# Two graph layers over a 4096 x 4096 adjacency: weights turned on TensorE, four feature buffers, earlier first masks, a shared last step

## What was changed

- The weights' attention columns are no longer made by DVE products with rows that PE had spread. PE turns both weight matrices, DVE copies them out, and three small PE products give the columns and the constants. The attention vectors and biases are loaded as columns, one number in each partition, two of them on SP between the loads of x.
- The weighted features g32 have four buffers, not two.
- The first four masks are converted at groups 2 to 5 of the preparation (before: 4 to 7), turned at groups 3 to 6 (before: 5 to 7 and after the loop), and stored at the last but one group.
- In the last two steps of layer 1, ACT widens one quarter and DVE three. The last step's masks are stored in two halves, one by ACT and one by DVE, and the last aggregation comes before the first weighted product of layer 2. Some small work between is put elsewhere.

The diff, cut to its core:

```diff
-        g32 = [prep(21, 512 * n, [GROUP, D]) for n in range(2)]
+        g32 = [prep(tile, 512 * n, [GROUP, D]) for tile in (21, 18) for n in range(2)]
+        wT = prep(23, 0, [2 * D])
+        w_ps, wa_ps = banks[:, 0, 0:2 * D], banks[:, 1, 0:6]
+        def by_act(k):
+            return (0, 2) if k < STEPS - 2 else (0,)
+        def by_dve(k):
+            return tuple(n for n in range(4) if n not in by_act(k))
+        def half_store(copy, h):
+            g, c, first = GROUPS - 1, QUARTERS - 1, GROUP * (GROUPS - 1) + 2 * h
+            return copy(store[:, first:first + 2, c * QW:(c + 1) * QW].bitcast(U16),
+                        turned[:, (STEPS - 1) % 2, 2 * h:2 * h + 2].rearrange("p t q l -> p t (q l)").bitcast(U16))
...
 SP, among the four loads of x:
+                if g < 2:
+                    sp.dma_start(a_cols[:, g:g + 1], w_att.rearrange("(s d o) -> s d o", s=2, o=1)[g]
+                                 ).then_inc(a_landed, 16)
...
 ACT:
-            act.dma_start(row_in[:, 0:2 * D], w_att.rearrange("(o d) -> o d", o=1)).then_inc(w1_landed, 16)
-            act.dma_start(row_in[:, 2 * D:4 * D], a_gat.rearrange("d o -> o d")).then_inc(w1_landed, 16)
             act.dma_start(w1[:, 0:D], w_gat).then_inc(w_landed, 16)
+            for s in range(2):
+                act.dma_start(a_cols[:, 2 + s:3 + s], a_gat.rearrange("(s d) o -> s d o", s=2)[s]).then_inc(a_landed, 16)
+            act.dma_start(b_col[:, :], b_fc.rearrange("(d o) -> d o", o=1)).then_inc(a_landed, 16)
+            act.dma_start(b_att_sb[:, :], b_att.to_broadcast([P, 1])).then_inc(a_landed, 16)
...
-                if p >= 2:
-                    act.wait_ge(feat_ready, p - 1)
+                if p >= 4:
+                    act.wait_ge(feat_ready, p - 3)
...
                 first_part(p)
-            store_masks(0)
+                if p == PREPS - 2:
+                    store_masks(0)
...
-                widen(k - 1, 0)
-                widen(k - 1, 2)
+                for n in by_act(k - 1):
+                    widen(k - 1, n)
...
+                if k < STEPS - 1:
+                    store_masks(k)
+                elif k == STEPS - 1:
+                    grow_out(1)
+                    act.wait_ge(mask_turned, first_of[k] + 2)
+                    half_store(nc.scalar.copy, 0).then_inc(stored, 1)
+                    grow_out(2)
...
+                    excess_part(0, 0, 0)
+                    grow_out(3)
...
+            act.wait_ge(converted, emptied[3])
+            features(0, 0)
+            grow_out(4)
...
 DVE:
             def first_weights():
                 dve.wait_ge(w_landed, 16 * 2)
-                dve.wait_ge(rows_spread, 1)
-                link(nc.vector.tensor_tensor(w_prod, att_row, ... , ALU.mult))
-                nc.vector.tensor_reduce(wcat[:, D - 1:D + 1], w_prod, AX.X, ALU.add)
...
+                dve.wait_ge(w_turned, 1)
+                nc.vector.tensor_copy(wT, w_ps).then_inc(wT_ready, 1)
...
+                dve.wait_ge(a_landed, 16 * 6)
+                dve.wait_ge(wa_done, 1)
+                nc.vector.tensor_copy(wcat[:, D - 1:D + 3], wa_ps[:, 0:4]).then_inc(w0_ready, 1)
...
-            constants()
             for p in range(PREPS):
                 weigh(p)
                 if p == 1:
                     second_weights()
-                if p >= GROUP:
-                    convert(p - GROUP)
+                if 2 <= p < 2 + GROUP:
+                    convert(p - 2)
...
+                if k == STEPS - 1:
+                    dve.wait_ge(mask_turned, len(plan))
+                    half_store(nc.vector.tensor_copy, 1).then_inc(stored_dve, 1)
...
 PE:
-            pe.wait_ge(w1_landed, 16 * 4)
-            nc.tensor.matmul(banks[:, 0, :], ones[0:1, :], row_in[:, 0:4 * D], start=True, stop=True)
-            nc.tensor.matmul(banks[:, 1, 0:D + 1], ones[0:1, :], row_in[:, 4 * D:5 * D + 1], start=True, stop=True)
-            nc.tensor.matmul(b_col_ps, row_in[:, 4 * D:5 * D], ones[0:1, 0:1], start=True, stop=True
-                             ).then_inc(rows_spread, 1)
+            pe.wait_ge(w_landed, 16 * 2)
+            nc.tensor.transpose(w_ps[:, 0:D], w0, ident[:, :])
+            nc.tensor.transpose(w_ps[:, D:2 * D], w1[:, 0:D], ident[:, :]).then_inc(w_turned, 1)
             turn_x(0)
+            pe.wait_ge(wT_ready, 1)
+            pe.wait_ge(a_landed, 16 * 6)
+            nc.tensor.matmul(wa_ps[:, 0:2], wT[:, 0:D], a_cols[:, 0:2], start=True, stop=True)
+            nc.tensor.matmul(wa_ps[:, 2:4], wT[:, D:2 * D], a_cols[:, 2:4], start=True, stop=True)
+            nc.tensor.matmul(wa_ps[:, 4:6], b_col[:, :].to_broadcast([P, P]), a_cols[:, 0:2], start=True, stop=True
+                             ).then_inc(wa_done, 1)
             turn_x(1)
...
-                if p > GROUP:
-                    turn_masks(p - GROUP - 1)
-            turn_masks(GROUP - 1)
+                if 3 <= p < 3 + GROUP:
+                    turn_masks(p - 3)
...
-            pe.wait_ge(feats_ready, 1)
-            pe.wait_ge(stored, STEPS - 1)
-            weighted(0, 0, 0)
             for n in range(4):
                 aggregate(STEPS - 1, n)
+            pe.wait_ge(feats_ready, 1)
+            pe.wait_ge(grown, 4)
+            weighted(0, 0, 0)
             pe.wait_ge(stored, STEPS)
+            pe.wait_ge(stored_dve, 1)
             weighted(0, 0, 1)
```

More of the change, by code:

```diff
@@ L112, in fast_path @@
         minus1, one = sb("minus1", [P, 1], F32), sb("one", [P, 1], F32)
-        b_col, row_mean = sb("b_col", [P, 1], F32), sb("row_mean", [P, 1], F32)
+        b_col, row_mean, b_att_sb = (sb(n, [P, 1], F32) for n in ("b_col", "row_mean", "b_att_sb"))
+        a_cols = sb("a_cols", [P, 4], F32)
         dconst, w1sd, a_sum = sb("dconst", [P, 4], F32), sb("w1sd", [P, 4], F32), sb("a_sum", [P, 2], F32)
@@ L146, in fast_path @@
         xT = [prep(20, 512 * n, [GROUP * P]) for n in range(2)]
-        g32 = [prep(21, 512 * n, [GROUP, D]) for n in range(2)]
+        g32 = [prep(tile, 512 * n, [GROUP, D]) for tile in (21, 18) for n in range(2)]
         w0, w1 = prep(22, 0, [D]), prep(22, 128, [D + 4])
[L149 to L153, removed]
+        wcat, last_rep, bias_last, ones = (prep(22, n, [w]) for n, w in ((384, COLS), (640, P), (768, D), (896, P)))
+        wT = prep(23, 0, [2 * D])
+        w_ps, wa_ps = banks[:, 0, 0:2 * D], banks[:, 1, 0:6]
         plan = pieces()
         first_of = [GROUP * k for k in range(STEPS + 1)]
+        emptied = [max(i for i, p in enumerate(plan) if p[2] == n) + 1 for n in range(4)]
         def landing(i):
@@ L177, in fast_path @@
             "ident_ready", "ident16_ready", "consts_ready", "pool_step", "warm_ready"))
-        prep_step, w0_ready, w1sd_ready, w_made, back_ready, dconst_ready, rows_spread, bias_out = (sem(n) for n in (
-            "prep_step", "w0_ready", "w1sd_ready", "w_made", "back_ready", "dconst_ready", "rows_spread", "bias_out"))
+        prep_step, w0_ready, w1sd_ready, w_made, back_ready, dconst_ready, w_turned, wT_ready, wa_done = (sem(n) for n in (
+            "prep_step", "w0_ready", "w1sd_ready", "w_made", "back_ready", "dconst_ready", "w_turned", "wT_ready", "wa_done"))
         x_turned, xT_ready, h_ready, e_ready, e_held, g_ready, hi_ready, feat_ready = (sem(n) for n in (
             "x_turned", "xT_ready", "h_ready", "e_ready", "e_held", "g_ready", "hi_ready", "feat_ready"))
-        converted, mask_turned, stored, grown_act, grown_dve, ring_used = (sem(n) for n in (
-            "converted", "mask_turned", "stored", "grown_act", "grown_dve", "ring_used"))
+        converted, mask_turned, stored, stored_dve, grown_act, grown_dve, ring_used = (sem(n) for n in (
+            "converted", "mask_turned", "stored", "stored_dve", "grown_act", "grown_dve", "ring_used"))
         sums_out, fin_ready, fin_read, fin_step, var1_ready, pool_root, rstd1_ready = (sem(n) for n in (
@@ L207, in ring_slot, with grown_count @@
             return ring1[:, n, :].rearrange("p (b t l) -> p b t l", b=2, t=GROUP)
+        def by_act(k):
+            return (0, 2) if k < STEPS - 2 else (0,)
+        def by_dve(k):
+            return tuple(n for n in range(4) if n not in by_act(k))
+        def grown_count(k, n):
+            mine = by_act if n in by_act(k) else by_dve
+            return sum(len(mine(i)) for i in range(k)) + mine(k).index(n) + 1
+        def half_store(copy, h):
+            g, c, first = GROUPS - 1, QUARTERS - 1, GROUP * (GROUPS - 1) + 2 * h
+            return copy(store[:, first:first + 2, c * QW:(c + 1) * QW].bitcast(U16),
+                        turned[:, (STEPS - 1) % 2, 2 * h:2 * h + 2].rearrange("p t q l -> p t (q l)").bitcast(U16))
         def half(k, h):
@@ L269, in _ @@
             nc.gpsimd.memset(one[:, :], 1.0).then_inc(consts_ready, 1)
-            pool.wait_ge(consts_ready, 5)
+            nc.gpsimd.memset(bias_last, 0.0).then_inc(consts_ready, 1)
+            pool.wait_ge(consts_ready, 6)
             def last_part(p):
```

(100 more changed lines are left out.)

32 lines of the change are left out of this document (6 added, 26 removed).

## The program it belongs to

```python
def _L0_gnn_ref(X, A, W_fc, b_fc, w_att, b_att):
    H = X @ W_fc + b_fc
    s_src, s_dst = H @ w_att[:d], H @ w_att[d:]
    scores = s_src[:, None] + s_dst[None, :] + b_att
    alpha = softmax(where(A > 0, scores, -1e9), axis=1)
    return alpha @ H

def _L1_gnn_ref(x, adj, W, a):
    h = x @ W
    e = leaky_relu(h @ a[:D, 0][:, None] + (h @ a[D:, 0])[None, :], 0.01)   # condensed
    return elu(softmax(where(adj > 0, e, -1e12), axis=1) @ h)

x = _layernorm(x + _L0_gnn_ref(x, adj, ...))
x = _layernorm(x + _L1_gnn_ref(x, adj, ...))
```

## Where the time went without the edit

| what | value |
|---|---|
| median of 3 runs | 468.76 us (467.96 to 470.11) |
| the profiled execution | 469.58 us, span 467.6 us |
| PE / DVE / ACT / POOL busy | 417.3 / 342.8 / 337.6 / 105.7 us |
| chain that ended last | PE 65%, DVE 13%, ACT 10%, POOL 6%, issue 3%, DMA 2% |
| moved from HBM | 69.34 MB |
| layer 1 PE group (L873) / layer 2 (L915, L935) | 128.6 / 139.9 and 85.8 us busy |

### Its profile

The page is one execution under the profiler, slowest core; times in us unless marked ns, Lnnn a source line. Parts: engine busy times, 40 slices in busy tenths (PEclk is TensorE's granted clock), DMA queues, the critical chain, the costliest instruction groups (busy, mean ns, idle before and its releaser), DMA issues.

```text
span 467.6 us, 5770 instructions
## 1 busy us (share of the span) xinstructions
PE 417.3 (89%) x1804; PEld 257.7 (55%) x1804; DVE 342.8 (73%) x621; ACT 337.6 (72%) x410; POOL 105.7 (23%) x146
## 2 busy tenths in 40 slices
PE   3949999999999998969999999999999999989920
PEld 2847877878787786835444444444444444434420
DVE  1598878989898896727677666766785888887563
ACT  2447788888888988588679787787787666675352
POOL 1350002112020211010330000000003866669222
PEclk9987999999999999989999999999999999999975
DMA  8959999999997979500000000000000000000002
GB/s 289 409 175 337 406 409 407 408 410 407 407 409 276 381 286 347 189 0 1 0 0 1 0 0 0 0 0 0 0 1 0 0 23 24 22 22 24 0 1 69
DMA packets 23043, 71.78 MB, mean 154 GB/s; under 512 B 2277, under 2 KB 6632, under 8 KB 23016
## 3 DMA queue, kind: packets, MB, share of 16 engines
q1 hardware_dynamic: 22864, 71.38, 40.1%
q10 hardware_dynamic: 152, 0.07, 0.1%
HBM read 69.34 MB, written 2.10 MB: 153 GB/s over the span
## 4 chain that ended last, share of the span: by engine, by line
PE 65%; DVE 13%; ACT 10%; POOL 6%; issue 3%; DMA 2%; ACTq 0%; DVEq 0%; POOLq 0%
PE banks L915 26%; PE banks L873 23%; PE banks L935 7%; PE banks L860 5%; DVE ring L685 5%; POOL y L308 3%; DVE mask L542 2%; ACT ring L417 2%; ACT y L445 2%; ACT ring L380 2%; ACT ring L448 2%; DMA adj_sb<-in_adj 1%; DVE stats L723 1%; PE banks L847 1%; PE banks L888 1%
## 5 line engine op out<-in xcount | busy, mean ns | idle before, releaser
L685 DVE SCALAR_TENSOR_TENSOR ring<-ring,store 128x1536 f32<-128x1536 f32 x96 | 150.6, 1578 | 60.1 <-ACT ring L417 59.3
L915 PE MATMUL banks<-ring,feats 128*128 128x512 f32 x320 | 139.9, 598 | 5.4 <-ACT feats L414 4.2
L873 PE MATMUL banks<-ring,feat 128*128 128x512 f32 x512 | 128.6, 404 | 4.7 <-ACT ring L380 4.7
L873 PEld LDWEIGHTS banks<-ring,feat 128*128 128x128 f32 x512 | 96.1, 193 | 25.6 <-issue 5.2
L915 PEld LDWEIGHTS banks<-ring,feats 128*128 128x128 f32 x320 | 61.0, 192 | 81.7 <-issue 71.7
L417 ACT ACTIVATE ring<-grow_a,minus,fac 128x1536 f32<-128x1536 f32 x64 | 92.5, 1452 | 18.4 <-PE banks L915 18.3
L935 PE MATMUL banks<-ring,feats 128*128 128x512 f32 x192 | 85.8, 596 | 2.8 <-DVE ring L685 2.3
L373 ACT COPY store<-banks 128x2048 uint16<-128x2048 uint16 x32 | 59.7, 1864 | 20.9 <-PE banks L860 20.9
L380 ACT CAST ring<-store 128x1024 fp32r<-128x1024 uint8 x64 | 64.5, 1049 | 3.7 <-PE banks L873 2.9
L417 ACT ACTIVATE ring<-grow_b,minus,fac 128x1536 f32<-128x1536 f32 x32 | 52.9, 1680 | 18.7 <-PE banks L935 18.7
L935 PEld LDWEIGHTS banks<-ring,feats 128*128 128x128 f32 x192 | 35.3, 190 | 48.8 <-issue 46.2
(11 more groups left out here) (118 smaller groups left out, 269.9 us busy)
## 6 DMA issues: line engine op xcount, KB each, us to landing
store<-in_adj SPq DMA_DIRECT2D x72, 512.0 KB, 7.2
adj_sb<-in_adj SPq DMA_DIRECT2D x56, 512.0 KB, 6.8
x_sb<-in_x SPq DMA_DIRECT2D x4, 512.0 KB, 5.6
out_x<-y SPq DMA_DIRECT2D x8, 256.0 KB, 2.2
store<-in_L_gnn_W_fc SPq DMA_DIRECT2D x1, 64.0 KB, 2.0
store<-in_L_gnn_W ACTq DMA_DIRECT2D x1, 64.0 KB, 3.8
store<-in_L_gnn_w_att ACTq DMA_DIRECT2D x1, 1.0 KB
store<-in_L_gnn_a ACTq DMA_DIRECT2D x1, 1.0 KB
```

Of the source, the lines that this page charges most:

```text
L685: nc.vector.scalar_tensor_tensor(out=r, in0=r, scalar=1.0, in1=m, op0=ALU.add, op1=ALU.mult).then_inc(weights_ready, 1)
L873: last = nc.tensor.matmul(acc[:, g % 2, :], feat[:, 2 * q + b, part, :], ring1[:, n, b * GROUP * P:(b + 1) * GROUP * P], start=(q == 0 and ...
L915: ins = nc.tensor.matmul(acc_of(g), feats[:, u, :], ring[u][c][:, at_:at_ + BANK], start=isinstance(j, int) and j == 0, stop=last)
```

## Timing with the edit

Run time went down by 1.6%.

The changed kernel takes 461.08 us (median of 4 runs, 460.25 to 462.03), the kernel before 469.44 us over the same comparison (467.96 to 470.25). The ratio is 0.984 with a 95% interval from 0.9804 to 0.9876: 5.8 to 9.2 us off, 7.5 us in the middle. The profiled execution of the kernel after took 462.03 us; its span is 460.3 us against 467.6, so 7.3 us lie between the two traces. PE is busy for 413.1 us, before 417.3.

What follows compares the result with a forecast made beforehand. The prediction took TensorE, gapless from 240 us, to bound the end, so earlier gains carry through: preparation 2.5 + wait 4 + clock 1 = 7.5 us off 468.8, giving 461.3 us, 8 times in 10 between 456 and 467.

Steps and rivals of the forecast that it cites:

- Gains ahead of 240 us reach the end: Last stage: TensorE is busy without a gap from 240 us, so earlier inputs end the program about as much earlier.
- The handover, forecast as 5 us: From layer 1 to layer 2: 4 us of the wait for features saved, plus 1 us for the lower clock.
- The wait: At the handover: TensorE's 4.2 us wait for features, of which 4 us were counted as saved.
- The clock: Around the handover wait: the lower TensorE clock (0.83), counted as 1 us saved.
- Why the last masks were late: Before the last aggregation: masks turned by 196.56 us sit until 203.43 us behind ACT's other work.
- Sharing the last store and the widenings between ScalarE and VectorE: End of layer 1: halves stored by ACT and DVE let the last aggregation run straight after the one before.
- The preparation, forecast as 2.5 us: Before layer 1's aggregation: it should start 3 us earlier, with 2.5 us of that kept.
- the step that says where it comes from: In preparation: a 1.55 us conversion and about as much waiting disappear; PE sets the pace, ending near 30 us.
- Transfers and TensorE nearly balanced through layer 1: Through layer 1: transfers follow and run nearly balanced with PE, so 2.5 us of the 3 us lead is kept.
- The strongest way to slower: Late column loads and DVE's widenings delay the program to 472 us; slower by over 0.5% had chance 0.08.
- its premise: At the start: small column loads land behind the loads of x, some five microseconds after 6.44 us.
- its price: Late columns, and DVE's three of four widenings delaying the last aggregation, would bring the program to 472 us.

## Review

### Why the prediction was right

The forecast was 461.3 us (456 to 467) and the measured time is 461.08 us. The main cause of the outcome is the handover from layer 1 to layer 2. With that part of the change alone the kernel took 462.78 us against 467.67 (ratio 0.9893, 0.9865 to 0.9921), about 5.0 of the 7.5 us; with everything else and the old handover it took 466.98 us against 469.45 (ratio 0.9955, 0.9928 to 0.9983), about 2.1 us. The two add up to 7.1 us. The sum came out within half a microsecond, and part of that is luck: the two terms of the handover were off in opposite ways, and the gain of the preparation is known from its run only as 0.8 to 3.4 us.

**Gains ahead of 240 us reach the end: right.** TensorE is busy for all of the 60 us from 240 in both traces. The kernel after is 6.52 us ahead at a mark that both traces have shortly before that stretch, TensorE's last turning of the source values (236.88 against 243.40 us), and 7.3 us at the end of the span; the stretch behind TensorE's last work alone varies by about 0.6 us (18.9 to 19.5 us) over all traces.

**The handover, forecast as 5 us: right in sum, by luck: its two terms were off in opposite ways.** The forecast took 4 us for a wait of 4.2 us that would vanish and 1 us for the low clock around it. The wait was the term sized too large: only 2.75 us of it vanish. TensorE waited 4.22 us for features before and waits 1.47 us for widened masks after. The clock was the term sized too small. With the old order the first six products of layer 2 and the last aggregation took 7.95 us (205.80 to 213.75), and 8.85 us in the run with the old handover and the new preparation (201.56 to 210.41). At the full clock the last aggregation took 3.96 us, and six products take 2.6 us (the sixteen behind it took 6.87 us, 0.43 each). Against 3.96 + 2.6 the old order lost 1.4 to 2.3 us behind its wait. Together that makes 4.1 to 5.0 us; the stretch around the handover takes 47.98 us with the new one, and 52.06 to 53.04 us in four kernels with the old one. Behind the wait of 4.22 us the granted clock was 0.66 from 206 to 210 us in the kernel before, and 0.50, which is the 1.2 GHz level, from 200 to 206 us in the run with the old handover and the new preparation; behind the wait of 1.47 us it stayed at 1.00. The Trainium skill, "TensorE: Matmul & The Clock Gate", section "HAM oscillation — how this bites in real kernels", says that TensorE falls to half its clock when bursts of matmuls are parted by waits (there for transfers), and that this is paid again at each wait. The traces agree for the long wait; the short one was not paid for in this way.

**Why the last masks were late: this step failed.** The forecast said that they were turned by 196.56 us and lay until 203.43 us behind ScalarE's other work. Only the first half was turned then. TensorE turned the second half from 200.97 to 201.58 us, behind a whole aggregation, and ScalarE's other work held the store up by 1.85 us, no more; the store of both halves (1.84 us) and the features (0.53 us) make up the rest of the 4.22 us. What helps is an order in which TensorE turns masks between the parts of an aggregation (the last at 198.43 us after) and ScalarE stores the first half early; before, ScalarE waited 3.75 us there for TensorE and stored both halves in one go. Which of these two counts for more was not run apart. ScalarE before:

```profile
200.73 1.09 ACT L404 ACTIVATE grow_a<-banks 128x512 f32<-128x512 f32 x2 [3.75 <-PE banks L906]
201.85 1.67 ACT L417 ACTIVATE ring<-grow_a,minus,fac 128x1536 f32<-128x1536 f32 x1
203.43 1.84 ACT L373 COPY store<-banks 128x2048 uint16<-128x2048 uint16 x1
```

And after, the store of the first half:

```profile
194.59 1.01 ACT L224 COPY store<-banks 128x1024 uint16<-128x1024 uint16 x1 [0.72 <-PE banks L894]
```

The exchange on TensorE alone does not do it: with the last aggregation put first and nothing else, TensorE waited 5.17 us for the masks, and the kernel took 468.26 us against 469.45 (ratio 0.9979, 0.9953 to 1.0005).

**Sharing the last store and the widenings between ScalarE and VectorE, forecast as what lets the last aggregation follow at once: not shown to be needed.** With the new order and ScalarE doing both halves and two widenings of four, the kernel took 463.41 us (ratio 0.9894, 0.9872 to 0.9917), and with the sharing 462.78 us (0.9893, 0.9865 to 0.9921), which the noise does not tell apart. TensorE's wait grew from 1.47 to 1.78 us, about 0.3 us. In the one trace of that kernel, its slowest execution, the clock fell behind this wait and cost another 1.55 us; whether the sharing makes that rarer is not shown.

**The preparation, forecast as 2.5 us: right in size within the noise (2.1 us, 0.8 to 3.4), but the step that says where it comes from failed.** The forecast had aggregation start 3 us earlier, gave all of that to the earlier mask conversions, and nothing to the weights; TensorE was to set the pace, with its end near 30 us. Aggregation starts 1.87 us earlier (36.50 against 38.37 us). TensorE's last product of the weights with x did end at 29.4 us (before: 30.7), but VectorE sets the pace: it is busy for 5.45 us from 24 to 30 us and for all 6 us from 30 to 36, TensorE for 4.26 and 2.10. Behind the last group's weighting by VectorE, a conversion of 1.55 us is gone as forecast, yet the way from there to the aggregation became only 0.6 us shorter (6.4 to 5.8 us); the other 1.3 us are the last group coming earlier. Two of the conversions left there take 2.35 us in place of 1.29, and the first of them now runs beside GpSimd's last subtraction (until 34.7 us). Before, the four conversions of the second step:

```profile
33.34 2.35 DVE L542 TENSOR_SCALAR mask<-store 128x1024 uint8<-128x1024 int32 x2
...
36.42 1.29 DVE L542 TENSOR_SCALAR mask<-store 128x1024 uint8<-128x1024 int32 x2
```

And after:

```profile
30.60 2.35 DVE L574 TENSOR_SCALAR mask<-store 128x1024 uint8<-128x1024 int32 x2
...
33.48 2.35 DVE L574 TENSOR_SCALAR mask<-store 128x1024 uint8<-128x1024 int32 x2
```

The new weights path alone took 465.99 us against 467.67 (ratio 0.9962, 0.994 to 0.9984) and was 1.30 us ahead at the sixth group of layer 1. The four buffers with the earlier conversions alone were 1.71 us ahead there, but took 466.8 us (ratio 0.9989, 0.9965 to 1.0013): in their trace 0.9 us of the lead goes into a second wait for transfers near 181 to 187 us. A kernel with the old preparation lost as much in that stretch (24.5 us from the sixth group to the third-last aggregation, where others take 23.5 to 23.8), and the two parts together lost nothing (23.5 us), so this loss is not shown to come from the buffers. The two intervals overlap, so the runs do not show that the weights bring more than the buffers, only that the weights path, forecast at nothing, is faster by itself. Both together have a lead of 1.89 us at the sixth group, less than the sum, which fits two changes that shorten the same stretch. What decides how much of such a lead lives through the last transfers of layer 1 was not isolated.

**Transfers and TensorE nearly balanced through layer 1, so that most of the lead is kept: right.** A group takes 20.5 us in both traces, of which TensorE is busy for 19.7 us, and its sixteen pieces of 512 KB take 20.6 us at the 408 GB/s that the transfers hold there. From 60 to 176 us no engine waits for a transfer for more than 0.3 us in all, in the trace of before and in that of after, and a group takes 20.5 us whether the transfers had run on at 399 GB/s before or had fallen to 128. So a lead at the first aggregation lives on to the sixth group; the transfers that the earlier conversions freed did not speed it up.

**The strongest way to slower: its premise came half true, its price did not come.** The small loads were to land some 5 us later than before; the last column landed at 9.15 us, 2.7 us later than the last row before (6.44). But the first product of the weights with x started at 11.65 us, no later than before (11.87): 2.5 us lie between the landing and that product, and 5.4 us did when VectorE made products and sums of rows that TensorE had spread. VectorE's three widenings did not delay the last aggregation: TensorE waited there for ScalarE's quarter and then ran all sixteen products in 3.96 us.

### What to carry to other kernels

Where two stages meet, list for each engine what its first instruction of the new stage waits for, and check in the timeline when *all* pieces of that input are there: half of it early was worth nothing here while the engine's own order kept the other half back. A gap on TensorE cost its own length and the slow matmuls behind it; here 2.75 us less of waiting brought 4.1 to 5.0 us. A lead gained in a preparation can be smaller by the last transfer, so follow it along marks that both traces have, not just at the point where it was gained.

### What the runs showed of the hardware

Where loads of single columns joined the large transfers, less was moved. The first 12 us of the kernel before and of the kernel with the weights path alone, as windows:

```profile
0.00:12.00 12.00, 4.71 (x15) 3.29 (x15) 2.54 (x12) 2.83 (x5) 1.26 (x12) 1.00 0.83 292
```

```profile
0.00:12.00 12.00, 4.44 (x19) 3.70 (x20) 1.49 (x10) 2.33 (x4) 1.40 (x13) 1.00 0.74 234
```

The columns, six loads of 0.5 KB with one number in each partition, come with 860 more packets under 512 B (3137 against 2277), and in these 12 us the transfers move 58 GB/s less, 0.7 MB, which is 1.7 us at the 408 GB/s of later. The loads of x land in 6.9 us in place of 5.6. Not all of it need be the packets: SyncE issues two of the columns itself, 1.0 us, and starts to issue the pieces of adj at 4.54 us in place of 3.29. The two causes were not run apart. The Trainium skill, "DMA: Bandwidth & Descriptors", section "Bandwidth", calls transfers under 64 KB dominated by their descriptors; the trace of the kernel after agrees that the bytes do not set the time, with 4.6 to 6.5 us from issue to landing for 512 B and 2.0 to 2.3 us for 64 KB. The program did not get longer by it: with the weights path alone it took 465.99 us against 467.67.

A mask conversion on VectorE took 0.68 us while GpSimd was idle (19.88 us in the kernel after) and 1.55 us beside a GpSimd instruction of 1.27 us (23.54 and 26.46 us). That the one slows the other is read from such overlaps in the traces, not from a run of its own.

TensorE's clock made the same wait cost differently from run to run. The same wait of 4.22 us was followed by products of 4.28 us in one trace and 5.18 us in another, and a wait of 1.78 us once brought the last aggregation to 5.51 us where 1.47 us left it at 3.96. Near 182 us the first aggregation behind the waits for the last pieces took 5.3 us in the traces of before and after, behind waits of 1.43 and 1.27 us, and 3.7 us in the six others, where that wait was 0.25 to 0.83 us. So short waits can be followed by slow products that cost more than they do, 1.5 us and more; what decides it is not shown.
